# Key stores of a cross-attention kernel issued from SyncE behind the near transfers of their chunk, instead of from ScalarE

## The chip, the cores and the metric

The kernel runs on all 8 cores of one Trainium2 chip. Each core takes 128 of the 1,024 query rows; the keys and values of the whole context are worked out on every core again. The time is the device time of the slowest core, in microseconds; the time of a kernel is the median of its runs.

## The reference

```python
def attention(x, cond, Wq, bq, Wkv, bkv, Wp, bp):       # 16 heads of 16
    q = (x @ Wq + bq) * 0.25                             # 1024 rows
    k, v = split(cond @ Wkv + bkv)                       # 6404 rows of 256
    q, k = fq_sym(q, axis=-1), fq_sym(k, axis=-1)        # rounded to 127 steps per head row
    v = fq_sym(v, axis=2)                                # one step per column
    attn = fq_unsigned(softmax(q @ k.T), axis=-1)        # 255 steps
    return (attn @ v) @ Wp + bp
x = x + tanh(g_xattn) * attention(layernorm(x), ctx, ...)
x = x + tanh(g_ffn) * moe_ffn(layernorm(x), ...)         # 64 experts, 8 used per row, all computed
```

The context has 4 x 1601 = 6404 rows, and all queries attend to all of them.

## The kernel before

It is written engine by engine with hand-set semaphores; each engine runs its own list in order. Stage 1 makes keys and values, stage 2 the attention, stage 3 the experts. The change lies in stage 1.

**Stage 1** goes over the context in NC = 13 chunks of KC = 512 rows (the last has 260). For each chunk PE multiplies the keys (`project_k`) and the values (`project_v`), both as three products of split numbers. DVE rounds the keys to whole numbers with a scale per row and head (`quantise`), POOL splits the scaled keys into three bf16 parts (`split_keys`), PE turns these parts (`turn_keys`, L763) into PSUM bank `pt`, and ACT copies them to `turned` (`take_turned`, L549), a buffer in SBUF with two halves, used by chunk parity. From there they go two ways. `near(c)` on SP (L351) sends the rows of heads 0 and 1 straight to their place in `kT`, 48 KB each. `store(c)` on ACT (L556) sends the other rows to the DRAM tensor `kT_d` in two transfers (288 and 384 KB), from which SP later loads one head at a time (`load_head`, L358; L401 for head 2, whose last two chunks L404 takes from `turned`). `take_turned(c)` waits until the stores and near transfers of chunk c - 2 have landed, by `stored[c % 2]` and `near_in[c % 2]`.

The order by hand on ACT in a chunk is: `take_v` (L540, values out of PSUM), `split_high` (L535, for chunk c + 3), `take_turned`, `store`. Chunks 0 and 1 are turned one and a half chunks late, chunks 11 and 12 at the end: after the loop ACT does `take_turned(11)`, `store(11)`, the first rounding of the values (L607), `take_turned(12)`, `store(12)`, three more roundings, three copies of turned values (`keep_values`, L613), the exponential of head 0 (`exp`, L620), four more copies of turned values, the exponential of head 1, and from then on copies of packed words (L628) and an exponential per head. SP's list is: all loads of the context and small inputs, then for each chunk `near(c)` (with the load of the turned queries behind chunk 7), then the wait for the stores, the wait for the scores of head 0, and head 2's load (L401, L404).

**Stage 2** goes over 16 heads. PE multiplies the scores of a head in seven pieces (`scores`, L831) into a PSUM tile with two halves; DVE copies each piece to `s` and takes its maximum (L1136). ACT takes the exponential of a whole head as 8-bit numbers. PE turns them four bytes at a time (`turn_packed`, L859), ACT copies these words to SBUF (from head 13 on DVE takes some), POOL unpacks them (L498), and PE multiplies them with the values (`weigh`, L876). The first copy of head u on DVE waits for the exponential of head u - 2, and PE packs head u - 2 between the score pieces of head u. The packing of head 0 waits for six of ACT's seven copies of turned values. Those values are turned by PE (L814) between the score pieces of heads 0, 1 and 2.

Of the kernel before, what the change touches and what calls it, by code (L numbers as in the profile page):

```python
# [22 lines left out]
P = 128  # L23
# [3 lines left out]
HD = D // H  # L27
NK = 6404
KC = 512
NC = -(-NK // KC)  # L30
LASTW = NK - (NC - 1) * KC
NEAR = 2
# [40 lines left out]
def width(c):  # L73

    return KC if c < NC - 1 else LASTW
# [37 lines left out]
def program(nc, io):  # L113
    with ExitStack() as ctx:
        def sem(name):
            return ctx.enter_context(nc.semaphore(name))
# [9 lines left out]
        def size(specs):  # L126

            return sum(-(-prod(shape[1:]) * BYTES[dt] // ALIGN) * ALIGN for _, shape, dt in specs)
# [60 lines left out]
        for stage, specs in zip(stages, banks):  # L189
# [10 lines left out]
        turned, h, hT, wq, bq, qf, qint, qturn, qscale, qinv = (  # L200
            pre[n] for n in ("turned", "h", "hT", "wq", "bq", "qf", "qint", "qturn", "qscale", "qinv"))
# [26 lines left out]
        kT_d = nc.dram_tensor("kT_parts", (KD, P, PARTS, NK), BF16, kind="Internal").ap()  # L228
# [15 lines left out]
        turned_ready, turned_taken = sem("turned_ready"), sem("turned_taken")  # L244
        stored = [sem("stored0"), sem("stored1")]
# [56 lines left out]
        def rounding(k, piece):  # L302

            a, w = VPS[piece]
            return vint[:, k, a:a + w], vT[:, k, a:a + w], vinv[:, k:k + 1]
# [26 lines left out]
        def piece_buffer(u, c):  # L332
            return (NSC * u + c) % 2

        block = ctx.enter_context(nc.Block())

        @block.sync
        def _(sp):
# [6 lines left out]
            def near(c):  # L345
                if c == 0:
                    sp.wait_ge(made, 4)
                sp.wait_ge(turned_taken, c + 1)
                w = width(c)
                for u in range(0 if c < NC - 1 else 1, NEAR):  # L350
                    sp.dma_start(kT[0:QR, u, c * KC:c * KC + w],  # L351
                                 turned[u * HD:(u + 1) * HD, c % 2, :, 0, 0:w]).then_inc(near_in[c % 2], 16)
# [37 lines left out]
                sp.dma_start(dst, src).then_inc(ffn_in, 16)  # L390
            for c in range(NC):
                near(c)
                if c == 7:
                    sp.wait_ge(q_stored, 16 * PARTS)
                    sp.wait_ge(made, 3)
                    sp.dma_start(qT[0:QR, :, :], qT_d.rearrange("g (h d) t n -> (d t) (g h) n", d=HD)).then_inc(q_loaded, 16)
# [132 lines left out]
        def _(act):  # L529
            def split_high(c):  # L530
                act.wait_ge(ctx_in[c], 16)
                if c >= CTXS:
                    act.wait_ge(v_ready, c - CTXS + 1)
                at = slice(0 if c else D, width(c))
                nc.scalar.copy(ctx_hi[:, c % CTXS, :, at], raw(c, at)).then_inc(hi_ready, 1)  # L535

            def take_v(c):
                act.wait_ge(v_ready, c + 1)
                for k in range(KD):
                    nc.scalar.activation(vT[:, k, c * KC:c * KC + width(c)], v_out(c, k),  # L540
                                         ACT.Identity, bias=bv[:, k:k + 1]).then_inc(v_taken, 1)

            def take_turned(c):
                act.wait_ge(turned_ready, c + 1)
                if c >= 2:
                    act.wait_ge(stored[c % 2], STORES * 16 * (c // 2))
                    act.wait_ge(near_in[c % 2], 16 * NEAR * (c // 2))
                w = width(c) // 2
                nc.scalar.copy(turned[:, c % 2].bitcast(U32)[:, :, :, 0:w],  # L549
                               pt[:, :, :, :].bitcast(U32)[:, :, :, 0:w]).then_inc(turned_taken, 1)  # L550

            def store(c):
                act.wait_ge(turned_taken, c + 1)
                w = width(c)
                for g, rows in ((0, slice(NEAR * HD, P)), (1, slice(0, P))):
                    act.dma_start(kT_d[g, rows, :, c * KC:c * KC + w], turned[rows, c % 2, :, g, 0:w]).then_inc(stored[c % 2], 16)  # L556

            act.wait_ge(wk_in, 16)
            nc.scalar.copy(wkv_hi[:, :, 0:D], wkv[:, :, 0:D]).then_inc(w_hi, 1)
            act.wait_ge(first_in, 16)  # L560
# [11 lines left out]
            for c in range(NC):  # L572
                if c == 2:
                    take_turned(1)
                    store(1)
                take_v(c)
                if c == 1:
                    act.wait_ge(hT_turned, 1)
                    nc.scalar.copy(hT[:, :, :].rearrange("p k n -> p (k n)"), pq[:, 0:D]).then_inc(hT_ready, 1)
                if c + CTXS < NC:  # L580
                    split_high(c + CTXS)
                if c == 6:
                    act.wait_ge(q_turned, 1)
                    nc.scalar.copy(qturn[:, :, :].rearrange("p k n -> p (k n)"),
                                   pq[:, 0:P].bitcast(BF16)).then_inc(q_taken, 1)
                    act.wait_ge(made, 5)
                    nc.scalar.copy(q0[0:HD, :], pq[0:HD, 0:KC // 8].bitcast(BF16)).then_inc(q_taken, 1)
                    act.wait_ge(q_taken, 1)
                    for part in range(PARTS):
                        act.dma_start(qT_d[:, :, part, :].rearrange("g p n -> p g n"),  # L590
                                      qturn[:, :, :]).then_inc(q_stored, 16)
                if c == NC - 3:
                    act.wait_ge(ffn_in, 16 * 5)
                    nc.scalar.activation(tgates[:, :], gates[:, :], ACT.Tanh).then_inc(tanhs, 1)
                if 1 <= c < NC - 2:
                    take_turned(c if c > 1 else 0)
                    store(c if c > 1 else 0)
            take_turned(NC - 2)
            store(NC - 2)

            act.wait_ge(vsteps, 3)
            for n, (k, piece) in enumerate(((0, 0), (0, 3), (0, 1), (0, 2))):
                if n == 1:
                    take_turned(NC - 1)
                    store(NC - 1)
                out, values, inverse = rounding(k, piece)
                nc.scalar.activation(out, values, ACT.Copy, scale=inverse).then_inc(v_rounded_act, 1)  # L607

# [76 lines left out]
            for n in range(NG + 2):  # L685
                if n < NG:
                    w = (EG if n < NEG else 1) * I
# [4 lines left out]
                if n >= 2:  # L692
# [3 lines left out]
                    m, w = (P, 2 * P) if n - 2 < NEG else (I, P)  # L696
# [568 lines left out]
```

## Time and profile before

| | us |
|---|---|
| median of 3 runs | 308.2 |
| lowest, highest | 308.16, 318.94 |
| the profiled execution, time | 307.2 |
| its slowest core (core 0), span from first to last instruction | 305.3 |
| spans of cores 1 to 7 | 302.4, 302.8, 304.8, 303.1, 305.2, 303.5, 301.1 |
| PE busy in the span of core 0 | 260.0 (85%) |
| DVE busy | 257.6 (84%) |
| ACT busy | 211.6 (69%) |
| POOL busy | 207.8 (68%) |

Engines are PE (TensorE, matrix products), DVE (VectorE), ACT (ScalarE), POOL (GpSimd) and SP (SyncE, which only issues transfers). "ACTq" and "SPq" are the DMA issues of an engine; issues don't count as busy. In a row of a timeline stand the start and the duration in us, the engine, the line, the operation, the tiles it writes and reads, and how often it ran in a row; in brackets behind it how long its engine had been idle and what ended that idle time. An idle time runs from the end of the last work, so it holds the DMA issues too. Where not said otherwise, rows are of core 0.

### The profile page before, as it was taken

Reading aid. Unit: us, or ns where it says so; the run is one execution under the profiler, and the core shown is the slowest. Engines: PE = TensorE matmul, PEld = TensorE weight load, DVE = VectorE, ACT = ScalarE, POOL = GpSimd, SP = SyncE. Lnnn points to the kernel's source line nnn. Section 1 sums busy time; section 2 is a strip of 40 time slices with the busy share of each in tenths; the row PEclk is TensorE's granted clock in tenths of the full one; section 3 lists DMA queues with packets and bytes.
Section 4 is the critical chain, followed back from the end, with each engine's and each line's share of the span. In section 5 each row is a group of like instructions: output and inputs, shape, how many; then the busy total and the mean of one; then the engine's idle time right before and its main releaser. Section 6 shows DMA issues by size and latency. Waiting matters only on the chain.

```text
span 305.3 us, 6192 instructions; the slowest of 8 cores (301.1 to 305.3 us)
## 1 busy us (share of the span) xinstructions
PE 260.0 (85%) x2451; PEld 202.9 (66%) x2471; DVE 257.6 (84%) x440; ACT 211.6 (69%) x228; POOL 207.8 (68%) x147
## 2 busy tenths in 40 slices
PE   0878899999999996666888888888888797999996
PEld 0767788888888883333555555555555697788884
DVE  1599979999899889869999999999999986676631
ACT  3351544444544455998999999999999995866642
POOL 9459574777677669488788888889988874442221
PEclk9997999999999999979999999999999999999999
DMA  5899564333463334744898888944540029970000
GB/s 140 203 258 334 147 179 121 105 103 106 129 130 104 105 103 132 104 81 72 182 192 182 179 189 182 200 83 81 84 81 2 0 68 291 324 275 4 1 0 17
DMA packets 22386, 40.25 MB, mean 132 GB/s; under 512 B 4035, under 2 KB 16822, under 8 KB 21686
## 3 DMA queue, kind: packets, MB, share of 16 engines
q1 hardware_dynamic: 12390, 31.06, 43.0%
q10 hardware_dynamic: 9968, 8.81, 10.1%
q8 instruction: 19, 0.31, 0.4%
q14 instruction: 9, 0.07, 0.1%
HBM read 29.65 MB, written 8.93 MB: 126 GB/s over the span
## 4 chain that ended last, share of the span: by engine, by line
PE 45%; DVE 42%; ACT 6%; issue 2%; DMA 2%; ACTq 1%; SPq 1%; POOL 0%; DVEq 0%; POOLq 0%
DVE s L1136 32%; PE pt L763 5%; PE pacc L993 5%; PE pk L86 3%; PE pv L86 3%; PE pv L87 3%; PE pv L88 3%; PE pk L87 3%; PE pk L88 3%; PE pgu L86 2%; PE pgu L88 2%; PE pgu L87 2%; ACT e L620 2%; DMA vT<-in_ctx 2%; PE pk L721 2%
## 5 line engine op out<-in xcount | busy, mean ns | idle before, releaser
L1136 DVE TENSOR_SCALAR_CACHE_REDUCE s<-ps 128x1024 f32<-128x1024 f32 (+2 forms) x112 | 118.2, 1106 | 4.4 <-PE ps L831 3.0
L498 POOL TENSOR_SCALAR pT<-words 128x2048 bf16<-128x2048 uint8 (+1 forms) x56 | 86.8, 1575 | 17.2 <-ACT words L628 17.1
L620 ACT ACTIVATE e<-s,bias,sq 128x6404 uint8<-128x6404 f32 x15 | 85.9, 5727 | 2.6 <-DVE bias L1127 2.6
L831 PE MATMUL ps<-kT,qT 128*128 128x512 bf16 (+1 forms) x188 | 57.5, 378 | 19.0 <-DVE s L1136 12.9
L540 ACT ACTIVATE vT<-pv,bv 128x512 f32<-128x512 f32 (+1 forms) x25 | 15.7, 675 | 43.6 <-PE pv L88 43.6
L446 POOL TENSOR_TENSOR kr<-kq 128x1024 f32<-128x1024 f32 (+1 forms) x13 | 24.4, 1874 | 27.4 <-DVE kq L1081 27.3
L831 PEld LDWEIGHTS ps<-kT,qT 128*128 128x128 bf16 x208 | 13.6, 98 | 37.7 <-DVE s L1136 26.2
L86 PE MATMUL pk<-wkv_hi,ctx_hi 128*128 128x256 f32 x94 | 31.3, 333 | 3.9 <-DVE kint L1074 3.9
L876 PEld LDWEIGHTS po<-v,pT 128*128 128x128 bf16 (+1 forms) x832 | 27.8, 96 | 7.4
L859 PEld LDWEIGHTS pw<-ident,e 128*128 128x128 f32 x184 | 23.4, 145 | 13.1 <-issue 3.7
L859 PE MATMUL pw<-ident,e 128*128 128x128 f32 x184 | 28.6, 280 | 3.7 <-ACT vwords L613 2.4
L524 POOL TENSOR_TENSOR act_in<-gu,share 128x256 f32<-128x256 f32 (+1 forms) x17 | 12.0, 712 | 27.0 <-DVE gu L1221 27.0
L449 POOL TENSOR_TENSOR klo<-kr 128x1024 bf16<-128x1024 f32 (+1 forms) x13 | 28.0, 2152 | 1.0
L876 PE MATMUL po<-v,pT 128*128 128x16 bf16 (+1 forms) x832 | 28.2, 169 | 0.0
L87 PE MATMUL pk<-wkv_lo,ctx_hi 128*128 128x256 f32 x94 | 27.0, 287 | 0.0
L88 PE MATMUL pk<-wkv_hi,ctx_lo 128*128 128x256 f32 x94 | 26.8, 285 | 0.0
L1177 DVE TENSOR_TENSOR w_lo<-w,w_hi 128x1024 fp32r<-128x1024 f32 x14 | 17.2, 1231 | 7.9 <-ACT w_hi L667 7.9
L549 ACT COPY turned<-pt 128x1536 uint32<-128x1536 uint32 (+1 forms) x13 | 18.2, 1398 | 6.1 <-PE pt L763 4.7
L86 PEld LDWEIGHTS pk<-wkv_hi,ctx_hi 128*128 128x128 f32 x94 | 18.7, 199 | 4.4 <-issue 4.4
L436 POOL TENSOR_TENSOR ctx_lo<-vT,ctx_hi 128x512 fp32r<-128x512 f32 (+2 forms) x13 | 17.8, 1370 | 4.6 <-ACT ctx_hi L535 4.6
L86 PE MATMUL pv<-ctx_hi,wkv_hi 128*128 128x512 f32 (+1 forms) x50 | 20.7, 414 | 0.1
L628 ACT COPY words<-pw 128x512 uint32<-128x512 uint32 x40 | 20.7, 584 | 0.0
(194 smaller groups left out, 613.8 us busy)
## 6 DMA issues: line engine op xcount, KB each, us to landing
w<-in_experts SPq DMA_DIRECT2D x16, 768.0 KB, 9.9
kT<-kT_parts SPq DMA_DIRECT2D x13, 600.4 KB, 7.2
vT<-in_ctx SPq DMA_DIRECT2D x11, 512.0 KB, 13.3
kT_parts<-turned ACTq DMA_DIRECT2D x12, 384.0 KB, 5.1
kT_parts<-turned ACTq DMA_DIRECT2D x12, 288.0 KB, 4.1
kT<-turned SPq DMA_DIRECT2D x25, 48.0 KB, 3.6
kT<-kT_parts SPq DMA_DIRECT2D x1, 528.0 KB, 6.9
wkv<-in_Wkv SPq DMA_DIRECT2D x2, 256.0 KB, 5.0
```

The source lines that it names most:

```text
L86: nc.tensor.matmul(out, a_hi, b_hi, start=start, stop=False)
L87: nc.tensor.matmul(out, a_hi, b_lo, start=False, stop=False)
L88: return nc.tensor.matmul(out, a_lo, b_hi, start=False, stop=stop)
L446: pool.tensor_tensor(flat(kr1[:, b])[:, 0:n], flat(kq[:, b])[:, 0:n], split_view(kq, b)[:, 0:n], ALU.subtract).then_inc(rest_ready, 1)
L449: pool.tensor_tensor(klo[b][:, :, :].rearrange("p i d -> p (i d)")[:, 0:n], flat(kr1[:, b])[:, 0:n], split_view(kr1, b)[:, 0:n], ALU.subtr ...
L498: nc.gpsimd.tensor_scalar(*unpacking(u % 2, g), 1.0, 0.0, ALU.mult, ALU.add).then_inc(unpacked, 1)
L620: nc.scalar.activation(e8[:, u % 2, :], s[:, u % 2, :], ACT.Exp, bias=bias[:, u % 2:u % 2 + 1], scale=sq[:, u:u + 1], accum_out=sums[:, u: ...
L628: nc.scalar.copy(*taking(u, g)).then_inc(packed_taken, 1)
L831: mm = nc.tensor.matmul(ps[:, piece_buffer(u, c), b - a:b - a + m], qT[:, u, :], kT[:, u % 2, b:b + m], start=True, stop=True)
L859: mm = nc.tensor.transpose(out[0:m, (t % 4) * P:(t % 4 + 1) * P], ew[:, t * P:t * P + m], ident[:, :])
L876: mm = nc.tensor.matmul(po[:, u * HD:(u + 1) * HD], pT[0:m, u % 2, t, :], v[0:m, u, t, :], start=(t == 16 * order[0]), stop=(t == min(16 * ...
L1136: nc.vector.tensor_scalar(s[:, j, a:a + w], ps[:, piece_buffer(u, c), 0:w], 1.0, None, ALU.mult, ALU.max, accum_out=smax[:, j, c:c + 1]).t ...
```

## The change

`store` moves from ACT's list to SP's. On SP it stands behind `near(c)` for every chunk; the five calls on ACT go. The transfers themselves (bytes, shapes, semaphores and their counts) stay the same; they now go through SP's queue, which also carries the near transfers and all loads. No other line changes.

```diff
+        def store(queue, c):
+
+            w = width(c)
+            queue.wait_ge(turned_taken, c + 1)
+            for g, rows in ((0, slice(NEAR * HD, P)), (1, slice(0, P))):
+                queue.dma_start(kT_d[g, rows, :, c * KC:c * KC + w], turned[rows, c % 2, :, g, 0:w]).then_inc(stored[c % 2], 16)
+
         @block.sync
...
             for c in range(NC):
                 near(c)
+                store(sp, c)
                 if c == 7:
...
-            def store(c):
-                act.wait_ge(turned_taken, c + 1)
-                w = width(c)
-                for g, rows in ((0, slice(NEAR * HD, P)), (1, slice(0, P))):
-                    act.dma_start(kT_d[g, rows, :, c * KC:c * KC + w], turned[rows, c % 2, :, g, 0:w]).then_inc(stored[c % 2], 16)
-
...
                     take_turned(1)
-                    store(1)
                 take_v(c)
...
                     take_turned(c if c > 1 else 0)
-                    store(c if c > 1 else 0)
             take_turned(NC - 2)
-            store(NC - 2)
...
                     take_turned(NC - 1)
-                    store(NC - 1)
                 out, values, inverse = rounding(k, piece)
```

## Rows read from the trace of the kernel before

**Rows 1.** The page, part 4: the chain that ended last, by engine

```profile
PE 45%; DVE 42%; ACT 6%; issue 2%; DMA 2%; ACTq 1%; SPq 1%; POOL 0%; DVEq 0%; POOLq 0%
```

**Rows 2.** The same chain in order of time: start us, us, what

```profile
43.37 1.36 PE pt L763 x24
...
104.03 1.36 PE pt L763 x24
...
119.66 0.59 ACTq L556
...
142.10 0.97 DVE s L1136 x2
```

**Rows 3.** Timeline of ACT inside stage 1

```profile
73.67 1.27 ACT L540 ACTIVATE vT<-pv,bv 128x512 f32<-128x512 f32 x2 [4.02 <-PE pv L88]
```

**Rows 4.** Timeline of ACT at the handover from stage 1 to 2

```profile
108.21 1.50 ACTq L556 DMA_DIRECT2D kT_parts<-turned  x2
...
115.38 1.50 ACTq L556 DMA_DIRECT2D kT_parts<-turned  x2
116.93 2.00 ACT L607 ACTIVATE vint<-vT,vinv 128x2048 int8<-128x2048 f32 x1 [1.58 <-issue]
118.84 0.79 ACT L549 COPY turned<-pt 128x780 uint32<-128x780 uint32 x1
...
121.21 4.30 ACT L607 ACTIVATE vint<-vT,vinv 128x260 int8<-128x260 f32 x3 [1.58 <-issue]
125.41 1.53 ACT L613 COPY vwords<-pw 128x512 uint32<-128x512 uint32 x3
126.83 5.73 ACT L620 ACTIVATE e<-s,bias,sq 128x6404 uint8<-128x6404 f32 x1
```

**Rows 5.** Timeline of DVE in the same stretch

```profile
114.58 0.17 DVE L1122 RECIPROCAL vinv<-sv 128x2 f32<-128x2 f32 x1
...
123.49 0.21 DVE L1127 TENSOR_SCALAR bias<-nmax,sq 128x1 f32<-128x1 f32 x1
...
127.00 1.22 DVE L1136 TENSOR_SCALAR_CACHE_REDUCE s<-ps 128x1024 f32<-128x1024 f32 x1 [0.97 <-PE ps L831]
...
132.69 0.96 DVE L1136 TENSOR_SCALAR_CACHE_REDUCE s<-ps 128x772 f32<-128x772 f32 x1 [1.37 <-ACT e L620]
...
136.23 1.22 DVE L1136 TENSOR_SCALAR_CACHE_REDUCE s<-ps 128x1024 f32<-128x1024 f32 x1 [1.30 <-PE ps L831]
...
137.81 1.23 DVE L1136 TENSOR_SCALAR_CACHE_REDUCE s<-ps 128x1024 f32<-128x1024 f32 x1 [0.35 <-PE ps L831]
```

**Rows 6.** Timeline of PE in the same stretch

```profile
116.39 0.27 PE L763 MATMUL pt<-identb,klo 128*128 128x128 bf16 x2
...
126.12 0.41 PE L814 MATMUL pw<-ident,vint 128*128 128x128 f32 x2 [1.37 <-ACT vwords L613]
...
134.25 1.08 PE L859 MATMUL pw<-ident,e 128*128 128x128 f32 x4 [2.45 <-ACT vwords L613]
```

**Rows 7.** Busy times by stretch: us, five engines, PEclk, DMA share, GB/s

```profile
135.00:136.00 1.00, 1.00 (x5) 0.47 (x4) 0.00 (x0) 1.00 (x1) 1.00 (x2) 0.50 0.00 0
```

**Rows 8.** Timeline of SP at the handover

```profile
121.41 0.33 SPq L401 DMA_DIRECT2D kT<-kT_parts  x1
121.78 1.20 SPq L404 DMA_DIRECT2D kT<-turned  x2
```

**Rows 9.** Transfers of L404 (head 2's last two pieces), issue to landing

```profile
DMA to landing us min/median/max: 6.8/7.4/8.0
```

**Rows 10.** Near transfers on SP: durations of an issue in ns

```profile
L351 SPq DMA_DIRECT2D kT<-turned x25: 567/593/1063, 36.5 to 119.7; - x25
```

**Rows 11.** Stores of L556, all 26, issue to landing

```profile
DMA to landing us min/median/max: 4.0/4.8/6.7
```

**Rows 12.** Waits on core 5, 112 to 145 us: total, times, longest

```profile
DVE s L1136 <- PE ps L831: 2.3, 5, 0.7
DVE s L1136 <- ACT e L620: 1.4, 1, 1.4
```

## The prediction

> **What bounds the kernel now.** I read the chain of work that ended last first, by engine [rows 1]: PE holds 45% of the span and DVE 42%, and ACT, the engine that the change relieves, 6%. So most of what ACT saves can't count; the question is where its 6% lies. The chain in order of time tells. In the key and value stage it runs on PE alone: the block of 24 transposes of the key parts stands in it nine times from 43.37 to 104.03 us, one per chunk, so a chunk takes 60.66 / 8 = 7.58 us [rows 2]. Then comes a short stretch of handover, about 113.9 to 137.8 us, in which the chain lies on ACT, and in it are ACT's own DMA issues: the one at 119.66 us is a piece of the chain [rows 2]. From 137.8 us on it is DVE's copies of the scores (the one of head 3 at 142.10 is such a piece [rows 2]), up to the end of the last head.
>
> So there are three places to look at: ACT inside a chunk, ACT in the handover, and what SP and the transfers do with the stores.
>
> **Inside a chunk** ACT issues two stores, 1.50 us together (the row at 115.38 us) [rows 4]. Before the first value copy of the next chunk it has been without work for 4.02 us, and PE's value product ended that wait, not the issues [rows 3]. The issues lie within these 4.02 us, so ACT has 2.5 us to spare in each chunk. Taking 1.50 us out of each chunk gives nothing: PE's 7.58 us cover it. Were that cover gone, the 1.50 us would count only once PE had become 2.5 us per chunk quicker.
>
> **In the handover** nothing covers it. ACT's order by hand is: copy of chunk 11, its stores (115.38, 1.50), first rounding of the values (116.93), copy of chunk 12 (118.84), its stores (from 119.66 [rows 2], again two), three roundings (121.21), three copies of turned values (125.41), exponential of head 0 (126.83) [rows 4]. What each needs from others was ready: the inverse scale at 114.75 (114.58 + 0.17) [rows 5], the turned keys of chunk 12 at 116.66 (116.39 + 0.27) [rows 6]. So both issue pairs push all of ACT's work behind them, 3.0 us in sum.
>
> Redone without them, from core 0's rows: the first rounding starts at 115.40 and takes 1.91 until the next can start, so the copy of chunk 12 starts at 117.31 and ends at 118.10; the three roundings end 4.20 later, at 122.3. The first copy of turned values can follow at once. The third waits for PE, which turns values between score products that go at DVE's pace; I take 123.7 for that and 124.2 for its end. The bias of head 0 is there at 123.70 [rows 5]. Exponential 0 then starts at 124.2 instead of 126.83, 2.6 us earlier, and ends near 129.9.
>
> **What DVE gets of it.** Between 123 and 138 us DVE waits four times: 0.97 us at 127.00 (PE, which itself had stood 1.37 us for ACT's copy at 126.12 [rows 6]), 1.37 us at 132.69 (exponential 0), 1.30 us at 136.23 and 0.35 us at 137.81 (both PE, behind the packing of head 0, which began at 134.25 after 2.45 us of waiting for ACT's copies) [rows 5, 6]. All four come from ACT being late; they sum to 3.99 us. That is the most the change can give on this core. The last two also come with a slow clock: PE's granted clock was 0.50 at 135 to 136 us [rows 7], the lower of its two levels, 1.2 GHz, right after that wait of 2.45 us. With the wait gone I take the four transposes and two score products at the upper level.
>
> **What is late next.** Not ACT. The keys of head 2 are loaded by SP, issued at 121.41, and their last two pieces at 121.78 and about 122.4 [rows 8]; those land up to 8.0 us after issue [rows 9], so at 130.4. Before, that was hidden under exponential 0, which held DVE until 132.69. Now the exponential ends at 129.9 and DVE, without its 0.97 us, is free near 130.35; the landing is at 130.4, and the first score product of head 2 needs some 0.5 us behind it. DVE starts head 2 at 131.0, 1.7 us earlier than 132.69. The waits of 1.30 and 0.35 us fall away behind it: ACT's copies after exponential 0 take about 1.6 us (three more, as the 1.53 at 125.41 [rows 4]), to 131.5, and PE ends the second score product about then. The fourth copy of head 2 comes at 131.0 + (137.81 - 132.69) - 1.30 - 0.35 = 134.5, against 137.81: **3.3 us** on core 0. Exponential 1 needs a bias that follows the first copy of head 2: it starts at about 132.2 and, 5.73 long, ends at 137.9. The first copy of head 3, which waits for it, moves from 142.10 [rows 2] to 138.8. ACT is not the next bound, by 0.9 us.
>
> Core 5 ends within 0.1 us of core 0 and has less to gain: its DVE waited 2.3 us for PE and 1.4 us for the exponential in the same stretch [rows 12], 3.7 in all; less about 0.4 which the change doesn't touch (the score product that waits for POOL's key parts) and about 0.5 for the landing, 2.8 us. Cores 0 and 5 would end at 302.0 and 302.4; the slowest sets the time, so **2.9 us** is what I take. From 138 us on, the stage is DVE alone and everything behind it moves with it.
>
> **What SP takes on.** Its queue per chunk is now two near transfers and two stores. The near issues take 0.59 us each (up to 1.06 for the first of all) [rows 10]; the stores on SP I bound by 1.19 (two more at 0.59) and 2.1 us (two at 1.06), and take the 1.50 of ACT. A chunk then costs SP 2.7 us of 7.58, at a time when it only waits. The near transfers stay ahead of the stores. The store comes 1.2 us later than before, and the store of chunk c is awaited by ACT's copy of chunk c+2, two periods less a copy of 1.4 us, so 13.7 us, after the copy of c ended; a store landed within 6.7 us at most [rows 11]. Cost: 0. The tight place is chunk 10: its copy ended at 108.2 [rows 4], its second store is now issued near 110.2 and lands at 115 to 117; the copy of chunk 12, which waits for it, now wants to start at 117.3. It just holds. Behind the last stores on SP stand the loads of head 2: stores of chunk 12 issued from 118.7 to 120.3, so SP is free 1.1 us before 121.41. The query load behind near transfers of chunk 7 comes 1.5 us later and isn't used before stage 2. Cost on this core: 0.
>
> The Trainium skill has a rule that speaks against the change: "Perfetto Trace Analysis", section "DMA Optimizations", advises one issuing engine for transfers from HBM and another for those to HBM. By it the loads of head 2 lose what the forecast gains, and the time is that of the third rival below. The page's section "What "DMA-bound" means" in turn asks for an issuing engine that is solid with issues, which SP is not here.
>
> **Rivals.** (1) Forecast: 308.2 - 2.9 = 305.3 us. In the profiled execution that is 307.2 - 2.9 = 304.3: its slowest span is 305.3 with 1.9 around it, and it lies 1.0 under the median, so I carry the difference over to the median. Its own range goes from a gain of 4.0 (all four waits) to one of 2.1 (exponential 0's 2.6 less 0.5 for the landing): 304.2 to 306.1.
> (2) Head 2's keys land later than now, by 1 to 3 us, since they follow stores in one queue. For: they are already level with the next need. Against: all transfers are few here, and the stores are issued about 1 us earlier than before. Every us costs one: 306.3 to 308.3.
> (3) Slower: the loads of head 2 don't start before chunk 12's stores have landed. Second store issued at 119.4 plus up to 6.7 is 126.1; the load's pieces then need 8.0 more, 134.1 instead of 130.4. That is 3.7 us on a gain of 3.3; it turns to a loss from 3.3 us on, and with PE idle and at the lower clock again it is 309 to 310.
> (4) Stores land over 7 us after issue behind the near transfers, and the copy of chunk 12 waits for chunk 10: each us costs one, 306 to 308.5.
> (5) Nothing happens, since another order of work on ACT holds the handover: 308.2.
>
> **How the numbers follow.** Forecast 0.62, (2) 0.14, (3) 0.08, (4) 0.06, (5) 0.10. The range takes in (1), (2), (4), (5): 303.9 to 308.5. Two per cent is 6.2 us, about what a measurement of this kernel can tell from no change. All of the waits in the handover are 4.0 us, so faster by over 2% has hardly a case (0.02), slower by over 2% needs (3) with more than it names (0.03), and the same holds 0.95.
>
> **What would show it.** Right: no issue between ACT's copy of chunk 11 and its first rounding; exponential 0 starts near 124.2; DVE's waits of 0.97, 1.30 and 0.35 us gone, the one at 132.69 down to about 0.6 and released by PE or a transfer; granted clock 1.00 from 130 to 138 us; the 7.58 us per chunk unchanged; DVE's copies without a gap from 134.5 on. Wrong: a wait of the copy of chunk 12 for a transfer, head 2's pieces landing after 132 us, or a longer period per chunk. The sum fails where head 2's landing moves, since nothing hides it any more.

## Result and profile after: the time fell by 0.3%, a third of the forecast

| | before | after |
|---|---|---|
| median of 17 runs, us | 308.13 | 307.31 |
| ratio, 95% interval | | 0.997 [0.9956, 0.9985] |
| slowest span in the profile, us | 305.3 | 304.4 (core 2) |
| other spans | 301.1 to 305.2 | 299.2 to 303.9 |

The change gave 0.9 us (0.3% of 308.1) where 2.9 were forecast. By the ratio it is clear of noise, by size it is a third of the forecast. In the profiled execution four of the eight cores even ended 3.1 to 5.8 us earlier than before (cores 0, 3, 4 and 6), but that execution is one of the two fastest of the 17. Ratios and means of spans here and below leave disturbed runs (one or both dies of the chip at a lower clock) out and medians don't, which matters for e10 (its other runs have the median 304.7) and a little for e7 (307.2). In the mean of all 17 the spans are 299.7 us for the shortest of the eight cores, 302.5 for the mean core and 305.1 for the longest, against 301.6, 303.7 and 305.9 for the kernel before (71 executions, run beside the experiments below): 1.9, 1.1 and 0.8 us.

The part inside a chunk is as before, against [rows 2] (the chain in order of time, core 2; line numbers after the change differ by some lines):

```profile
44.81 1.36 PE pt L761 x24
...
105.47 1.36 PE pt L761 x24
```

Nine blocks again span 60.66 us: the issues taken out of ACT's chunks gave nothing, and those given to SP cost nothing.

The handover on ACT, against [rows 4] (timeline of ACT, core 2):

```profile
115.35 1.44 ACT L557 COPY turned<-pt 128x1536 uint32<-128x1536 uint32 x1 [0.51 <-PE pt L761]
116.69 2.01 ACT L605 ACTIVATE vint<-vT,vinv 128x2048 int8<-128x2048 f32 x1
118.60 0.80 ACT L557 COPY turned<-pt 128x780 uint32<-128x780 uint32 x1
119.28 4.30 ACT L605 ACTIVATE vint<-vT,vinv 128x260 int8<-128x260 f32 x3
123.48 1.16 ACT L611 COPY vwords<-pw 128x512 uint32<-128x512 uint32 x2
124.99 0.59 ACT L611 COPY vwords<-pw 128x512 uint32<-128x512 uint32 x1 [0.35 <-PE pw L812]
125.47 5.73 ACT L618 ACTIVATE e<-s,bias,sq 128x6404 uint8<-128x6404 f32 x1
```

From the copy of chunk 11 to the exponential of head 0 it is now 10.1 us. Before, it was 12.9 us, from this row to 126.83 [rows 4]:

```profile
113.91 1.44 ACT L549 COPY turned<-pt 128x1536 uint32<-128x1536 uint32 x1 [0.51 <-PE pt L763]
```

ACT gained the 2.8 us, and the one wait that was foreseen there (0.35 us for PE at the third copy) is there too.

What DVE got of it differs by core. Waits of DVE and PE between 112 and 145 us, first core 0, then core 5 (total, times, longest), against [rows 12]:

```profile
PEld ps L829 <- DMA kT<-turned: 0.9, 1, 0.9
PE ps L829 <- DMA kT<-turned: 0.7, 1, 0.7
DVE s L1134 <- PE ps L829: 0.4, 1, 0.4
```

```profile
DVE s L1134 <- PE ps L829: 4.3, 4, 3.0
PEld ps L829 <- DMA kT<-turned: 3.5, 1, 3.5
PE ps L829 <- DMA kT<-turned: 3.3, 1, 3.3
```

On core 0 all but 0.4 us of the 4.4 us of waiting is gone. On core 5 the waiting has grown from 3.7 to 4.3 us, and PE's row says for what: the last two pieces of head 2's keys. Their times from issue to landing (the transfers of L412, core 0, then core 5), against [rows 9]:

```profile
DMA to landing us min/median/max: 6.9/7.0/7.1
```

```profile
DMA to landing us min/median/max: 9.0/9.4/9.7
```

Over all eight cores the later piece took 5.8 to 8.0 us before and 6.3 to 9.7 after. In the chain of core 2, which set the time, this transfer stands where ACT's issues stood before:

```profile
123.24 0.59 SPq L412
...
123.87 8.38 DMA kT<-turned
...
132.29 0.50 PE ps L829 x2
```

On that core DVE's first copy of head 2 waits 1.35 us (timeline of DVE), now for PE behind this landing, where it had waited 1.37 us for the exponential before [rows 5]:

```profile
132.93 0.96 DVE L1134 TENSOR_SCALAR_CACHE_REDUCE s<-ps 128x772 f32<-128x772 f32 x1 [1.35 <-PE ps L829]
...
135.59 1.23 DVE L1134 TENSOR_SCALAR_CACHE_REDUCE s<-ps 128x1024 f32<-128x1024 f32 x1 [0.42 <-PE ps L829]
```

A core with a long wait shows the lower clock level too: on core 2 the granted clock is 0.50 at 133 to 134 us, after PE had stood 1.93 us for this transfer:

```profile
133.00:134.00 1.00, 1.00 (x5) 0.59 (x3) 1.00 (x4) 0.37 (x1) 1.00 (x2) 0.50 1.26 179
```

On core 5, with PE's wait of 3.3 us, it is 0.50 from 130 to 136 us; on core 0, which waited least, 1.00 from 130 to 138.

DVE's waits in the handover, summed per core, are 3.0 to 4.4 us before (mean 4.0) and 0.4 to 4.3 after (mean 1.8). By these waits the mean core won 2.2 us in this execution and core 5 nothing. But core 2 is the slowest, not core 5, and it did win in the handover. What it lost lies ahead of it: its first copy of head 0 begins at 116.10 us, where core 0's began at 114.67 before.

```profile
116.10 0.94 DVE L1134 TENSOR_SCALAR_CACHE_REDUCE s<-ps 128x772 f32<-128x772 f32 x1
...
141.19 0.96 DVE L1134 TENSOR_SCALAR_CACHE_REDUCE s<-ps 128x772 f32<-128x772 f32 x1
```

From there to the first copy of head 3 (141.19) it takes 25.1 us; core 0 took 27.4 before (114.67 to 142.10), and core 5, which began at 113.28, takes 27.3 now. So core 2 won 2.3 us in the handover and stood 1.4 behind ahead of it. This start varies from core to core in both kernels (113.0 to 115.1 before, 112.7 to 116.1 after), and the slowest core is the one with the largest sum of a late start and a late landing.

### The profile page after: what moved, and what is told of

Its sections match the earlier page's. It is cut to its first block, busy times and chain, and to the rows that moved or that the text cites. A ratio compares the mean times of both kernels' runs of the same rounds, so it can differ in the third digit from the quotient of the medians.

```text
span 304.4 us, 6192 instructions; the slowest of 8 cores (299.2 to 304.4 us)
## 1 busy us (share of the span) xinstructions
PE 260.2 (86%) x2451; PEld 203.3 (67%) x2471; DVE 258.1 (85%) x440; ACT 211.9 (70%) x228; POOL 206.2 (68%) x147
## 4 chain that ended last, share of the span: by engine, by line
PE 46%; DVE 42%; DMA 6%; ACT 2%; issue 2%; SPq 1%; POOL 0%; DVEq 0%; POOLq 0%
DVE s L1134 33%; PE pt L761 5%; PE pacc L991 5%; PE pk L86 3%; PE pv L86 3%; PE pv L87 3%; PE pv L88 3%; PE pk L87 3%; PE pk L88 3%; DMA kT<-turned 3%; PE pgu L86 2%; PE pgu L88 2%; DMA vT<-in_ctx 2%; PE pgu L87 2%; PE pk L719 2%
## 5 line engine op out<-in xcount | busy, mean ns | idle before, releaser
L454 POOL TENSOR_TENSOR kr<-kq 128x1024 f32<-128x1024 f32 (+1 forms) x13 | 24.3, 1873 | 27.4 <-DVE kq L1079 27.4
L444 POOL TENSOR_TENSOR ctx_lo<-vT,ctx_hi 128x512 fp32r<-128x512 f32 (+2 forms) x13 | 16.2, 1250 | 7.6 <-ACT ctx_hi L543 7.6
```

What stands on the lines that cost most here:

```text
L454: pool.tensor_tensor(flat(kr1[:, b])[:, 0:n], flat(kq[:, b])[:, 0:n], split_view(kq, b)[:, 0:n], ALU.subtract).then_inc(rest_ready, 1)
```

## Experiments

Three explanations stood against one another. A: head 2's loads land late because they follow stores in SP's queue. B: they land late because the stores of chunks 11 and 12 crowd the DMA engines, whatever the queue. C: the landing is not it, and the eleven early stores on SP cost what the handover gained.

Eleven kernels, each with its ratio to the kernel before in the same batch. That kernel had medians of 307.9 us beside e1 to e4, 307.4 beside e5 to e8 and 308.3 beside e9 to e11, so kernels are compared by their ratios. "Landing" is the later of head 2's last two pieces, from issue, "waits" DVE's waits in the handover, both least to largest of the eight cores in one profile, with the mean in brackets.

| stores of chunk 11, 12 | ahead of head 2's loads | median us | ratio [95%] | landing us | waits us |
|---|---|---|---|---|---|
| before: ACT, ACT | both | 308.13 | 1 | 5.8 to 8.0 (6.8) | 3.0 to 4.4 (4.0) |
| after: SP, SP | both | 307.31 | 0.997 [0.9956, 0.9985] | 6.3 to 9.7 (8.0) | 0.4 to 4.3 (1.8) |
| e1: only these two on SP | both | 307.36 | 0.998 [0.9961, 1.0] | 7.5 to 10.6 (9.1) | 0.8 to 5.2 (3.0) |
| e2: ACT, ACT, all others SP | both | 307.58 | 1.0003 [0.9978, 1.0028] | 5.8 to 8.3 (7.0) | 2.8 to 5.1 (3.6) |
| e3: SP, ACT | both | 307.51 | 0.999 [0.9968, 1.0011] | 6.8 to 10.4 (8.5) | 1.9 to 5.0 (3.2) |
| e4: SP, SP late | 11 only | 304.84 | 0.9901 [0.9878, 0.9924] | 5.9 to 8.4 (7.3) | 0.6 to 2.1 (1.2) |
| e5: ACT, ACT, back to back | both | 307.18 | 0.9975 [0.9951, 0.9998] | 6.5 to 10.7 (8.9) | 2.9 to 4.7 (3.6) |
| e6: SP late, SP late | none | 310.8 | 1.0088 [1.0057, 1.0118] | 5.5 to 7.8 (6.4) | 3.1 to 7.9 (5.6) |
| e7: SP, SP held | both | 307.53 | 0.9982 [0.9958, 1.0006] | 7.5 to 9.9 (8.7) | 1.5 to 5.0 (3.3) |
| e8: as e4, loads counted apart | 11 only | 304.67 | 0.989 [0.9859, 0.9922] | 6.1 to 8.0 (6.9) | 0.6 to 1.6 (0.9) |
| e9: ACT, SP | both | 305.8 | 0.9933 [0.9905, 0.996] | 5.8 to 7.5 (6.8) | 1.6 to 3.6 (2.3) |
| e10: as e4, chunks 0 to 10 on ACT | 11 only | 306.06 | 0.9901 [0.9862, 0.994] | 6.1 to 9.5 (7.2) | 0.6 to 3.2 (1.3) |
| e11: ACT, SP late | 11 only | 306.58 | 0.9954 [0.9931, 0.9977] | 5.3 to 7.0 (6.3) | 1.5 to 2.7 (2.0) |

### Which stores matter: e1 and e2

```diff
 # e1: chunks 0 to 10 on ACT as before
             for c in range(NC):
                 near(c)
-                store(sp, c)
+                if c in (11, 12):
+                    store(sp, c)
```

> Stores of chunks 0 to 10 stay on ACT as before, only those of chunks 11 and 12 are issued by SP. Theory A (queue: inside a chunk ACT's issues are covered by PE, and what matters at the handover is that head 2's loads now stand on SP's queue behind the stores of chunk 12): like the full change, 307.3 us, head 2's last two pieces landing 7 to 9.5 us after issue. Rival C (the eleven early stores on SP cost something that ate the gain): faster than the full change, about 305.5 us.

```diff
 # e2: chunks 11 and 12 on ACT as before
-                store(sp, c)
+                if c < 11:
+                    store(sp, c)
```

> The other half: stores of chunks 0 to 10 on SP, those of 11 and 12 on ACT. Theory A: like the kernel before, 308.1 us, DVE's waits in the handover 3 to 4.4 us on each core and head 2's last two pieces landing 5.8 to 8.0 us after issue. Rival C: slower than before, 309 us or more.

e1 comes out like the full change (0.998 beside 0.997), e2 like the kernel before (1.0003). The eleven early stores are free on either engine; everything lies in the last two. C is out.

### Queue or crowding: e3 and e4

```diff
 # e3, on SP and on ACT
-                store(sp, c)
+                if c < 12:
+                    store(sp, c)
...
                     take_turned(NC - 1)
+                    store(act, NC - 1)
```

> As the full change, but chunk 12's stores are issued by ACT in their old place. ACT is 1.5 us early at the handover instead of 3.0. Theory A (order in one queue): head 2's pieces land 6 to 8 us after issue on all eight cores as before, and the gain is about 1.5 us: 306.6. Rival B (the DMA engines are simply full, since the stores of chunks 11 and 12 come closer together, whatever the queue): the landings stay at 7 to 9.5 us on some cores, as in the full change, 307.3.

```diff
 # e4, on SP
-                store(sp, c)
+                if c < 12:
+                    store(sp, c)
...
                              turned[2 * HD:3 * HD, c % 2, :, 0, 0:width(c)]).then_inc(heads_in[0], 16)
+            store(sp, 12)
```

> As the full change, but on SP the stores of chunk 12 are issued behind the three loads of head 2 instead of ahead of them. Theory A: head 2's pieces land within 6.5 us of issue on all cores, DVE's waits in the handover fall to under 1 us on every core, and the time is 308.1 - 3.3 = 304.8 us. Rival B: landings improve by under 1 us and the time stays at 307. Head 3's load may now wait for these stores: if they land later than 9 us after issue, 1 us of the gain goes.

e4 came out at 304.84, a gain of about 3 us by its ratio, with the waits down to 0.6 to 2.1 us on every core. So head 2's landing was what ate the gain. Here the mean core won 2.7 us over six executions and the slowest 3.2, so the eight cores alone take nothing away when the loads land in time. The order on SP is now as its timeline on core 7 shows: near transfer of chunk 12, head 2's loads, then the stores:

```profile
117.94 0.86 SPq L358 DMA_DIRECT2D kT<-turned  x1
121.37 0.33 SPq L410 DMA_DIRECT2D kT<-kT_parts  x1
121.74 1.20 SPq L413 DMA_DIRECT2D kT<-turned  x2
122.99 1.23 SPq L340 DMA_DIRECT2D kT_parts<-turned  x2
```

e4 alone doesn't say why, and its landings aren't under 6.5 us on all cores, as theory A wanted. e3 speaks against A: chunk 12's stores are in ACT's queue, not ahead of the loads in theirs, and head 2's pieces land as late as ever, here on core 0 (DVE waits 5.0 us on it):

```profile
DMA to landing us min/median/max: 9.2/9.8/10.4
```

### Crowding by itself: e5, e7, e9

e5 is the kernel before with both pairs of stores behind the copy of chunk 12, all on ACT.

```diff
             take_turned(NC - 2)
-            store(NC - 2)
...
                     take_turned(NC - 1)
+                    store(NC - 2)
                     store(NC - 1)
```

> All stores on ACT as before, but those of chunk 11 are held back until behind the copy of chunk 12, so both pairs go out one after the other (1.5 us apart instead of 4.3), ahead of head 2's loads and in another queue than they. ACT issues as much as before. Theory B (closeness: the two pairs run into each other on the DMA engines): head 2's last pieces land 8 to 10 us after issue and DVE waits 5 us or more in the handover; 309 us. Theory A (only the shared queue of SP delays head 2): pieces land 6 to 8 us after issue as before, 308.

The landings did what B said, up to 10.7 us, with no store on SP at all (core 2):

```profile
DMA to landing us min/median/max: 8.9/9.8/10.7
```

The time and the waits did not: 307.2 us instead of 309, and 2.9 to 4.7 us of waiting instead of 5 or more. I had overlooked that with chunk 11's issues moved back, the first rounding and the copy of chunk 12 start 1.5 us earlier. So does exponential 0: on core 0 it comes 11.5 us after the copy of chunk 11 begins (112.78), where it took 12.9. ACT's timeline shows why four issues now hold it less than before:

```profile
114.12 2.01 ACT L608 ACTIVATE vint<-vT,vinv 128x2048 int8<-128x2048 f32 x1
115.57 0.57 ACTq L340 DMA_DIRECT2D kT_parts<-turned  x1
116.02 0.80 ACT L556 COPY turned<-pt 128x780 uint32<-128x780 uint32 x1
116.18 2.39 ACTq L340 DMA_DIRECT2D kT_parts<-turned  x3
118.62 4.30 ACT L608 ACTIVATE vint<-vT,vinv 128x260 int8<-128x260 f32 x3 [1.80 <-issue]
```

The first two issues are of chunk 11, whose copy has ended by then; the first runs under the rounding and the second in part under the copy of chunk 12. Before, each pair stood right behind its own copy, with nothing of ACT's running meanwhile. ACT stands 1.80 us for all four, where it stood 1.58 us for each pair before [rows 4]. The late landing took part of this away again: the ratio of 0.9975 is a gain of 0.8 us.

e7 holds chunk 12's stores back on SP by waiting for the sixth score piece of head 0, ahead of the loads.

```diff
                 near(c)
+                if c == NC - 1:
+                    sp.wait_ge(scored, NSC - 1)
                 store(sp, c)
```

> As the full change (chunk 12's stores on SP ahead of head 2's loads), but they wait for the sixth score piece of head 0, about 1.5 us, which gives them the distance to chunk 11's stores and to head 2's loads that they had before the change. Theory B (closeness): landings of head 2's last pieces go back to 6 to 8 us and the time to 305.5 to 306. Theory A (the shared queue): landings stay at 7 to 9.5 us, and the loads are issued up to 0.5 us later too: 307.5 to 308.

This went against B as I had put it: landings stayed at 7.5 to 9.9 us, and the time didn't fall. But the hold didn't give back the old distances in full. On core 0 chunk 11's stores went out at 116.8 and chunk 12's at 120.4, 3.6 us apart instead of 4.3, and chunk 11's, behind two near issues on SP, went out 5.0 us ahead of head 2's load instead of 6.0. e7 can't tell these from the shared queue; e9 can. There chunk 11's stores are on time, from ACT, and chunk 12's are in SP's queue ahead of the loads.

```diff
-                store(sp, c)
+                if c != 11:
+                    store(sp, c)
...
             take_turned(NC - 2)
+            store(act, NC - 2)
```

> As the full change, but chunk 11's stores are issued by ACT in their old place, on time; only chunk 12's go through SP, ahead of head 2's loads. The distance between the two pairs is about 4.9 us, more than before (4.3), but chunk 12's stores share head 2's queue. ACT is 1.5 us early at the handover. Theory B (closeness of the two pairs): head 2's last pieces land 6 to 8 us after issue; about 306.6. Theory A (shared queue): 7.5 to 9.5 us, and 307.5 to 308.

Landings are 5.8 to 7.5 us, the largest of them on cores 0 and 5; core 0's:

```profile
DMA to landing us min/median/max: 6.3/6.9/7.5
```

So stores ahead of loads in one queue don't hurt by being in one queue (e9), and another queue doesn't protect the loads (e3, e5). What hurts is that chunk 11's stores go out late. How close they come to chunk 12's doesn't sort the kernels: about 1.3 us (e3 and e5), 2.0 to 2.3 (after and e1) and 3.6 us apart (e7), all with largest landings of 9.7 to 10.7. What does is how much goes out shortly ahead of head 2's load. In the kernel after, e1, e3, e5 and e7, both pairs go out within 5.0 us ahead of it (chunk 11's first store 4.7 to 5.0 us), and the mean landing is 8.0 to 9.1 us. In the kernel before, e2 and e9, chunk 11's stores are 6.0 us or more ahead, in e4, e8 and e10 chunk 12's are behind it, and the mean is 6.8 to 7.3 (with a single core of e10 at 9.5). No kernel varies this distance alone, so it is what all runs fit and not a law. e9 beat its number too: 0.9933 is a gain of 2.1 us, where B had said 1.5.

The profile shows the crowd. DMA share and GB/s are the last two columns of the busy times by stretch; core 5 of the changed kernel:

```profile
120.00:121.00 1.00, 0.69 (x6) 0.37 (x4) 1.00 (x4) 1.00 (x2) 0.34 (x1) 1.00 1.22 90
121.00:122.00 1.00, 1.00 (x8) 0.62 (x6) 0.96 (x4) 0.81 (x2) 0.61 (x1) 1.00 1.36 70
122.00:123.00 1.00, 0.94 (x6) 0.40 (x4) 1.00 (x4) 0.84 (x2) 1.00 (x2) 1.00 1.38 63
123.00:124.00 1.00, 0.58 (x4) 0.39 (x5) 1.00 (x3) 1.00 (x1) 1.00 (x2) 1.00 1.07 74
124.00:125.00 1.00, 0.90 (x7) 0.47 (x6) 1.00 (x3) 1.00 (x1) 1.00 (x2) 1.00 1.48 254
```

For four microseconds the engines' busy share is 1.07 to 1.38 and they move 63 to 90 GB/s, then 254. The same core of the kernel before has such a stretch too, but a shorter one, between faster ones:

```profile
121.00:122.00 1.00, 0.92 (x7) 0.72 (x8) 0.34 (x3) 0.62 (x2) 1.00 (x1) 1.00 0.68 157
122.00:123.00 1.00, 0.56 (x6) 0.30 (x3) 1.00 (x3) 1.00 (x1) 0.14 (x1) 1.00 1.26 118
123.00:124.00 1.00, 0.99 (x6) 0.62 (x7) 0.96 (x4) 1.00 (x2) 0.00 (x0) 1.00 1.37 71
124.00:125.00 1.00, 0.97 (x8) 0.47 (x5) 1.00 (x4) 1.00 (x1) 0.00 (x0) 1.00 1.43 185
```

Why the rate falls so far, and why only on some cores, stays open. The distance doesn't explain the difference between cores: on all eight cores of the changed kernel chunk 11's stores go out 4.76 to 4.77 us ahead of head 2's load, and the landings are 6.3 to 9.7. Chunk 12's stores have rows of 520 bytes where the others have 1,024; whether that is it was not tried.

### How far back: e6, e8, e10, e11

e6 puts chunk 11's stores behind head 2's loads too.

```diff
-                store(sp, c)
+                if c < 11:
+                    store(sp, c)
...
                              turned[2 * HD:3 * HD, c % 2, :, 0, 0:width(c)]).then_inc(heads_in[0], 16)
+            store(sp, 11)
+            store(sp, 12)
```

> As the version with chunk 12's stores behind head 2's loads (304.8 us), with chunk 11's stores behind them too. Both theories: head 2's pieces land at 5 to 6.5 us, since nothing is ahead of them, and DVE waits under 1 us in the handover. But four stores now lie ahead of head 3's load, which ends its transfers near 137 to 139 us where head 3 is needed at 138.5: within 0.5 us of 304.8, or 1 to 2 us slower if head 3's keys come late.

Slower than the kernel before. Head 2's pieces land in 5.5 to 7.8 us, but SP doesn't load head 3 until all stores have landed, and these took up to 11.9 us. On core 4 head 3's load goes out at 135.25 instead of near 130, and the wait moves one head on (waits, 112 to 145 us):

```profile
DVE s L1137 <- PE ps L832: 7.9, 3, 6.9
PEld ps L832 <- DMA kT<-kT_parts: 7.6, 1, 7.6
```

e8 is e4 with head 2's last two pieces on a semaphore of their own, which PE waits for before the sixth score product only.

```diff
-                             turned[2 * HD:3 * HD, c % 2, :, 0, 0:width(c)]).then_inc(heads_in[0], 16)
+                             turned[2 * HD:3 * HD, c % 2, :, 0, 0:width(c)]).then_inc(held_in, 16)
+            store(sp, 12)
...
-                        pe.wait_ge(heads_in[u % 2], 16 * (u // 2 + (HELD if u % 2 == 0 else 0)))
+                        pe.wait_ge(heads_in[u % 2], 16 * (u // 2))
+                    if c == 5 and u == 2:
+                        pe.wait_ge(held_in, 16 * HELD)
```

> Chunk 12's stores behind head 2's loads, and head 2's last two pieces (rows of chunks 11 and 12, used only by its sixth and seventh score product) counted on a semaphore of their own, so that the first score product waits for the large load alone. With it the wait of 0.3 to 1.5 us at head 2's first copy should go, all DVE waits in the handover but 0.4 us: 304.0 us, 0.8 under the version without the split. If head 2's first copy then waits for the exponential of head 0 instead, no more than 0.3 us is gained.

304.67 us and 0.989 [0.9859, 0.9922], beside 304.84 and 0.9901 [0.9878, 0.9924]: the worst wait is 1.6 us instead of 2.1, but the times can't be told apart.

e10 is e4 with chunks 0 to 10 back on ACT; e11 is e4 with chunk 11 back on ACT.

```diff
 # e10, on SP
-                if c < 12:
+                if c in (11,):
                     store(sp, c)
 # e11, on SP and on ACT
-                if c < 12:
+                if c < 11:
                     store(sp, c)
...
             take_turned(NC - 2)
+            store(act, NC - 2)
```

> Stores of chunks 0 to 10 on ACT as before; chunk 11's on SP, chunk 12's on SP behind head 2's loads. If all of the gain lies in the last two chunks (theory A and B alike), this is as good as the version that moves every store: 304.8 us, DVE waits 0.6 to 2.1 us per core.

> As the version with chunk 12's stores behind head 2's loads, but chunk 11's are issued by ACT in their old place, so ACT has one of the two issue pairs in its path. If each pair of 1.5 us holds DVE by its length, less what the loads of head 2 hold anyway, the time is 304.8 + 1.0 to 1.5 = 305.8 to 306.3 us, with head 2's last pieces landing at 5.5 to 7 us. If ACT's issues were not what held the handover before, it is 304.8.

e10's ratio is e4's, 0.9901: the stores of the last two chunks do all of it. e11 gives 0.9954 of 308.31, 306.9 us, where the same ratio for e4 would be 305.3: one pair of issues, 1.5 us, back in ACT's path costs about 1.6 us (with intervals of 0.7 us on either side of each time). The exponential of head 0 shows again as something DVE waits for (core 0):

```profile
DVE s L1137 <- PE ps L832: 1.0, 3, 0.4
DVE s L1137 <- ACT e L621: 0.6, 1, 0.6
```

## Why the prediction was wrong, by its own steps

- **Inside a chunk: nothing.** Right. 60.66 us for nine blocks in both kernels, and e1 and e2 show it from both sides.
- **The handover: both pairs of issues hold ACT, 3.0 us; exponential 0 starts 2.6 us earlier.** Right: 2.8 us by the rows, and e11 against e4 puts about 1.6 us on one pair.
- **DVE's four waits of 3.99 us come from this; 3.3 us on core 0.** Right for core 0, where the waits fell from 4.4 to 0.4 us. It moved by 4.0, more than 3.3, since in this execution its pieces landed in 7.1 us and not in 8.0.
- **Head 2's keys are late next.** Right that they are, and nothing hides them. The prediction named this as the place where its sum fails.
- **They land at 130.4, as before.** Wrong, and this is the step that failed. The sum kept the landing of the old schedule, issue plus 8.0 us, for a schedule in which the stores ahead of it had moved. On core 2 they landed at 132.25, 8.4 us after issue, on core 5 9.7 us after issue. The 8.0 was the largest of the eight cores before (mean 6.8); after, 8.0 is the mean and 9.7 the largest, and in e1, which has the same last stores, 9.1 and 10.6. A late landing also cost more than its length: from 7.4 us (core 4, DVE waits 0.7) to 9.7 (core 5, 4.3) each us cost about 1.6, by an estimate from these two cores; rival (2) had one for one.
- **What SP takes on: cost 0.** Half right. The query load and the copies of chunks 10 and 12 waited for nothing, as said. But "the store comes 1.2 us later" was priced only by who waits for the store. Its real price was in what the transfers do to each other: counted from the copy of chunk 11, chunk 11's stores went out 1.3 us later and chunk 12's 1.0 us earlier (118.09 and 120.08 on core 2), so that both stood within 4.8 us ahead of head 2's load where it had been 6.0.
- **The slowest core.** Core 5's row was taken to leave 0.9 us less than core 0; all cores were taken to gain alike. The waits had been much the same on every core, 3.0 to 4.4 us; what replaced them varies, 0.4 to 4.3 us. That took the smaller part of the gain: over all runs the mean core won 1.1 us and the slowest 0.8. The larger part, from 2.9 down to 1.1, is what the later landings cost on the mean core (with landings in time, in e4, it won 2.7); the 2.2 us by the waits above is of one of the fastest executions.
- **Rival (2)**, later landings that cost 1 to 3 us for 306.3 to 308.3, is what happened, at 0.14, and the measured 307.3 lies in it. Its reason, stores ahead in one queue, was wrong (e3, e9). Rival (3), the loads behind the stores altogether for a loss, did not come; (4) and (5) neither.

The rule of the Trainium skill quoted in the prediction ("Perfetto Trace Analysis", section "DMA Optimizations": one issuing engine for inputs, another for outputs) does not decide here. e3 keeps it for the last stores and lands at up to 10.4 us, e9 breaks it and lands at 7.5. What holds is the Trainium skill's "DMA: Bandwidth & Descriptors", section "Issuing engines are not separate DMA queues": transfers share the same engines whoever starts them, and another issuer only saves the time of issuing. e5 agrees, with stores from ACT holding loads from SP to 10.7 us after issue.

## What to carry to other kernels

Taking DMA issues off an engine that is on the path gave nearly their full length here (2.8 of 3.0 us on ACT), but the transfers keep a place in time among others: after such a move list what each transfer now follows and how closely, and order the issues by who needs them first (here loads ahead of the last stores: 304.8 us instead of 307.3, ratio 0.990 instead of 0.997), but not so far that the next user of the stores waits (e6: 310.8). A landing that was hidden is no constant: when it becomes the bound, ask what now goes out shortly ahead of it, and look at all cores. One profiled execution can flatter: here the mean core won 2.2 us by its waits in the profile and 1.1 over 17 executions. And on eight cores a wait of fixed length that is replaced by one that varies is worth somewhat less than its mean gain (0.8 against 1.1 us).

## What the runs showed of the hardware that was not expected

Between 120 and 124 us core 5's DMA engines showed a busy share of 1.07 to 1.38 at 63 to 90 GB/s, and one microsecond later moved 254 GB/s: in this stretch a busy share near or over 1 says little about the rate. The near transfer of chunk 12, 24 KB, issued between the two pairs of stores, took 9.3 us to land on core 7 of the changed kernel, while the near pair of chunk 11, 48 KB each, took 2.2; before, none of the last three near transfers took more than 4.6 on any core. The queue made no difference that these runs could show. And issues on ACT hid in part under work that ACT had already begun: four of them held it 1.80 us (e5) where two pairs, each behind its own copy, had held it 1.58 us each.
